# A fifth tile's row sums taken by TensorE, with one PSUM bank used twice an image

## Chip, cores and metric

One core of one Trainium2 chip. The metric is device time in microseconds (us), as the median of the runs; the kernel before takes 2627.83 us (three runs, 2627.7 to 2628.35).

## What is computed

The input x has 16 images of 256 channels and 128 x 128 pixels, float32. It is normalised per channel with the mean and variance over all images and pixels. Three gates are then built: for each of three orientations (over H, over W, over the channels) the maximum and the mean along one axis go through a 7 x 7 convolution and a sigmoid. The output is x plus gamma times the mean of the three gated copies.

```python
def _zpool(z):
    return jnp.stack([z.max(axis=1), z.mean(axis=1)], axis=1)
def _gate(z, w, b):
    return jax.nn.sigmoid(_conv7(_zpool(z), w, b))
mean = x.mean(axis=(0, 2, 3), keepdims=True)
var = x.var(axis=(0, 2, 3), keepdims=True)
x_norm = (x - mean) * jax.lax.rsqrt(var + EPS)
x_norm = x_norm * bn_w.reshape(1, -1, 1, 1) + bn_b.reshape(1, -1, 1, 1)
x1 = jnp.transpose(x_norm, (0, 2, 1, 3))
o1 = jnp.transpose(_gate(x1, wH, bH) * x1, (0, 2, 1, 3))
x2 = jnp.transpose(x_norm, (0, 3, 2, 1))
o2 = jnp.transpose(_gate(x2, wW, bW) * x2, (0, 3, 2, 1))
o3 = _gate(x_norm, wS, bS) * x_norm
return x + gamma * (o1 + o2 + o3) / 3.0
```

Because the mean and variance need all of x, x is read twice. The first phase reads every image once and gathers statistics; the second reads it again, gates it and writes it.

## The kernel before

An image is cut into 16 tiles of 8 rows (`k` is 0 to 15). A tile holds 128 partitions by 2 halves of the channels by 1024 pixels. SBUF (`image`) holds one whole image. SyncE reloads a tile's place for the next image when every engine has read it (lines 296 to 307). The change touches only the first phase, where each engine has a function `sweep1` that goes over the tiles of one image and is repeated for 16 images.

For each image the first phase needs these pools.

- VectorE (line 739) keeps a running maximum over the tiles in PSUM (`gates_ps`), one instruction for each half of a tile. After tile 15 it reduces that maximum over the rows (line 759) and signals `h_maxed`.
- ScalarE (line 564) squares each half with a running sum for the variance, and signals `squared`.
- TensorE turns (transposes against an identity matrix) each row block into `conv_ps`, adding them up: 16 turns a tile, the sum over H (line 885).
- The sum over the 128 pixels of each row (over W) is made in one of two ways. For the tiles in `GROUP` TensorE makes it: `group_w` (line 905) adds 16 more turns into the PSUM banks of `turn_ps`, two tiles a bank, and ScalarE copies a bank to SBUF (`grouped`, line 569) two tiles after the second of them; TensorE then adds each copy into `csum_ps` with a masked matmul (line 895). For the other tiles (`FOLDED`) GpSimd makes it: it adds the two halves of each row (line 472), then the halves of that (line 475), for every second such tile a third time (line 479), and VectorE reduces what is left into `wsum` (line 751).

The folds go through two buffers in turn, `b = i % 2`, where `i` counts the folded tiles of an image. GpSimd waits on `fold_used` before it writes a buffer that VectorE may still have to read (line 470). `GROUP` is tiles 1, 5, 9 and 13, so twelve tiles are folded.

The image ends with a chain over four engines. VectorE signals `h_maxed`; ScalarE multiplies that maximum by a sign (line 573) and signals `pools_ready`; TensorE, which has first waited for ScalarE's last copy and added it (line 895), turns the maxima and the row sums into `csum_ps` and signals `pools_turned`; ScalarE copies the results out (lines 579 and 580), signals `pools_out` and issues a DMA (line 583). Only then does ScalarE square the first tile of the next image. TensorE's next image waits for `pools_out`, VectorE's first fold reduction of the next image for `pools_turned`, and GpSimd's `add_h` (line 405), which stands ahead of its third folded tile, for `pools_out`.

After the last image a short chain makes the statistics, and the second phase starts. The second phase uses none of the changed names apart from the buffers, which are free by then.

Of the kernel before, what the change touches and what calls it, by code (L numbers as in the profile page):

```python
# [8 lines left out]
ACT = mybir.ActivationFunctionType  # L9
# [7 lines left out]
def triple_gate_kernel(nc, x, bn_w, bn_b, w_h, b_h, w_w, b_w, w_s, b_s, gamma, out):  # L17
# [8 lines left out]
    N, C, H, W = x.shape  # L26
    P = 128
    HALVES = C // P
    ROWS = 8
# [18 lines left out]
    UNITS = TILES * HALVES  # L48
# [6 lines left out]
    BANDS = 3 * 2 * TAPS  # L55
    FLIPS = -(-BANDS // 4)
    IDENTS = 11
    GROUP = (1, 5, 9, 13)
    FOLDED = [k for k in range(TILES) if k not in GROUP]
    GROUPED = UNITS // len(GROUP)  # L60
    WIDE = TPX // P
    SLICES = P // ROWS
    MASK_AT = (TILES - 1) * ROWS
# [33 lines left out]
    with ExitStack() as ctx:  # L97
# [10 lines left out]
        image = sb("image", [P, TILES, HALVES, TPX])  # L108
        normed = sb("normed", [P, 2, HALVES, TPX])
# [23 lines left out]
        row_mask = sb("row_mask", [P, MASK_AT + P])  # L133
# [2 lines left out]
        folded = scaled[:, :, :].rearrange("p b (f r w) -> p b f r w", f=HALVES, w=W // 2)  # L136
        fold2 = cmax_b[:, :, :, :, :].rearrange("p f b r c -> p f (b r c)")
        folded2 = fold2.rearrange("p b (f r w) -> p b f r w", f=HALVES, w=W // 4)
        grouped = normed[:, 0, 1, :].rearrange("p (t c) -> p t c", c=C)
        h_total = normed[:, 1, 1, TPX - C:TPX]  # L140
        square_junk = normed[:, 0, 0, :]
        hmax = normed[:, 1, 0, 0:HALVES * W].rearrange("p (f w) -> p f w", w=W)
# [10 lines left out]
        turn_ps = pb("turn_ps", [P, 2, QPX])  # L153
        csum_ps = pb("csum_ps", [P, QPX])
# [30 lines left out]
        w_grouped = sem("w_grouped")  # L185
        grouped_out = sem("grouped_out")
        masked = sem("masked")
        h_added = sem("h_added")
        fold_used = sem("fold_used")
# [46 lines left out]
        def tile(n, k):  # L236
            return n * TILES + k
# [27 lines left out]
        def folds(n, i):  # L265

            return n * len(FOLDED) + i

        def third(i):

            return i % 2 == 1

        def thirds(n, i):
            return n * (len(FOLDED) // 2) + i // 2


        OUT_ROWS = {UP: slice(0, H // 2), LOW: slice(H // 2, H)}
# [94 lines left out]
        def _(pool):  # L372
# [83 lines left out]
            def sweep1(n, first=False):  # L456

                for i, k in enumerate(FOLDED):
                    b = i % 2
                    if first and i == 2:  # L460
                        make_mask()
                    if first and i == 3:
                        make_lines()
                    if first and i == 4:
                        pickers()
                    if not first and i == 2:
                        add_h(n - 1)
                    pool.wait_ge(loaded[k], 16 * (n + 1))
                    if not (first and i < 2):
                        pool.wait_ge(fold_used, folds(n, i) - 1)  # L470
                    px = image[:, k].rearrange("p f (r w) -> p f r w", w=W)
                    pool.tensor_tensor(folded[:, b], px[:, :, :, 0:W // 2], px[:, :, :, W // 2:W],  # L472
                                       ALU.add).then_inc(fold_ready, 2 * HALVES if k - 1 in GROUP else HALVES)
                    pool.wait_ge(fold_ready, tile(n, k + 1) * HALVES)
                    pool.tensor_tensor(folded2[:, b], folded[:, b, :, :, 0:W // 4],  # L475
                                       folded[:, b, :, :, W // 4:W // 2], ALU.add).then_inc(fold2_ready, 1)
                    if third(i):
                        pool.wait_ge(fold2_ready, folds(n, i + 1))
                        pool.tensor_tensor(folded2[:, b, :, :, 0:W // 8], folded2[:, b, :, :, 0:W // 8],  # L479
                                           folded2[:, b, :, :, W // 8:W // 4], ALU.add).then_inc(fold3_ready, 1)  # L480
# [63 lines left out]
        def _(act):  # L544
            with nc.allow_non_contiguous_dma(reason="294 taps, a line for each band matrix; parameters"):

                act.dma_start(taps_in[0:2 * TAPS, :], w_h.rearrange("o i a b -> (o i a) b")).then_inc(tapped, 16)
                for g, src in ((1, w_w), (2, w_s)):
                    for i in range(2):
                        at = (g * 2 + i) * TAPS  # L550
                        act.dma_start(taps_in[at:at + TAPS, :], src[0, i].rearrange("a b -> b a")
                                     ).then_inc(tapped, 16)
                for g, src in enumerate((b_h, b_w, b_s, gamma)):
                    at = BIAS + g if g < 3 else G3
# [3 lines left out]
            def sweep1(n, first=False):  # L558
                for k in range(TILES):
                    act.wait_ge(loaded[k], 16 * (n + 1))  # L560
                    for f in range(HALVES):
                        if not (first and k == 0 and f == 0):
                            act.wait_ge(squared, tile(n, k) * HALVES + f)
                        act.activation(square_junk, image[:, k, f, :], ACT.Square, bias=col(SHIFT, f),  # L564
                                       accum_out=squares[:, n, k, f:f + 1]).then_inc(squared, 1)
                    if k in (GROUP[1] + 2, GROUP[3] + 2):
                        half = int(k > GROUP[2])
                        act.wait_ge(w_grouped, GROUPED * (n * len(GROUP) + 2 * half + 2))
                        act.activation(grouped[:, 2 * half:2 * half + 2].rearrange("p t c -> p (t c)"),  # L569
                                       turn_ps[:, half, :], ACT.Identity).then_inc(grouped_out, 1)  # L570
                act.wait_ge(h_maxed, n + 1)
                for f in range(HALVES):
                    last = act.activation(hmax[:, f], hmax_raw[:, f], ACT.Identity, scale=col(SIGN, f))
                last.then_inc(pools_ready, 1)
                act.wait_ge(pools_turned, n + 1)
                if not first:
                    act.wait_ge(pools_kept, 16 * n)
                    act.wait_ge(h_added, n + 1)
                act.activation(pools[:, 0, :], conv_ps[:, 0:C], ACT.Identity)
                act.activation(pools[:, 1:3, :].rearrange("p a c -> p (a c)"), csum_ps[:, :],  # L580
                               ACT.Identity).then_inc(pools_out, 1)
                act.wait_ge(pools_out, n + 1)
                act.dma_start(kept[n], pools[:, :, :]).then_inc(pools_kept, 16)
# [285 lines left out]
        def _(pe):  # L869
            pe.wait_ge(consts, IDENTS)  # L870

            def turn(dst, src, start=True, stop=True):

                return pe.matmul(dst, src, ident[:, :], start=start, stop=stop, is_transpose=True,  # L874
                                 skip_group_check=True)

            def sweep1(n, first=False):
                for k in range(TILES):
                    pe.wait_ge(loaded[k], 16 * (n + 1))
                    if not first and k == 0:  # L880
                        pe.wait_ge(pools_out, n)
                    for f in range(HALVES):
                        for r in range(ROWS):

                            last = turn(conv_ps[:, f * P:(f + 1) * P], image[:, k, f, r * W:(r + 1) * W],
                                        start=(k == 0 and f == 0 and r == 0),
                                        stop=(k == TILES - 1 and r == ROWS - 1))
                        last.then_inc(h_summed, 1)
                    if k in GROUP:
                        group_w(n, k, first)  # L890
                if first:
                    pe.wait_ge(masked, 3)
                for t, k in enumerate(GROUP):
                    pe.wait_ge(grouped_out, 2 * n + t // 2 + 1)
                    pe.matmul(csum_ps[:, C:2 * C], row_mask[:, MASK_AT - k * ROWS:MASK_AT - k * ROWS + P], grouped[:, t],  # L895
                              start=t == 0, stop=False, skip_group_check=True)
                pe.wait_ge(pools_ready, n + 1)
                pe.wait_ge(fold_used, folds(n + 1, 0))
                for f in range(HALVES):
                    turn(csum_ps[:, f * P:(f + 1) * P], hmax[:, f], start=False)  # L900
                for f in range(HALVES):
                    last = turn(csum_ps[:, C + f * P:C + (f + 1) * P], wsum[:, f], start=False)
                last.then_inc(pools_turned, 1)

            def group_w(n, k, first=False):

                t = GROUP.index(k)
                if not first and t % 2 == 0:
                    pe.wait_ge(grouped_out, 2 * (n - 1) + t // 2 + 1)
                    pe.wait_ge(bands_ready, FLIPS)  # L910
                for f in range(HALVES):
                    at = t % 2 * C + f * P
                    for w in range(WIDE):
                        last = turn(turn_ps[:, t // 2, at:at + P], image[:, k, f, w::WIDE],
                                    start=t % 2 == 0 and f == 0 and w == 0, stop=w == WIDE - 1)
                last.then_inc(w_grouped, GROUPED)

            sweep1(0, True)
            pe.wait_ge(banded, 16)
            for n in range(FLIPS):  # L920
                if n >= 2:
                    pe.wait_ge(bands_ready, n - 1)
                for i, band in enumerate(range(4 * n, min(4 * n + 4, BANDS))):

                    groups = QROWS if band >= 2 * 2 * TAPS else 1
                    for g in range(groups):
                        rows = slice(g * P // groups, (g + 1) * P // groups)
                        last = pe.matmul(turn_ps[rows, n % 2, i * P:(i + 1) * P], bands_flat[:, band, g::groups],
                                         mirror, start=True, stop=True, is_transpose=groups == 1,
                                         skip_group_check=True, tile_position=(0, rows.start))  # L930
# [227 lines left out]
```

## Time and profile before

| | |
|---|---|
| median of three runs | 2627.83 us |
| the profiled execution | 2630.57 us |
| its span, first to last instruction | 2628.8 us |
| last ScalarE copy of image 15 starts | 828.54 us after the span's start |
| busy over the whole span: VectorE, GpSimd, TensorE, ScalarE | 96%, 81%, 77%, 77% |
| mean granted clock of TensorE | 0.755 |

The profile is of one execution. Shares over the whole span mix the two phases, so the first phase has to be read from its own stretches of the trace. Engines are named PE (TensorE), PEld (TensorE's weight loads), DVE (VectorE), ACT (ScalarE), POOL (GpSimd) and SP (SyncE).

### The profile page before, as it was taken

The page shows a single profiled execution, that of the slowest core. Times are in us where ns is not written, and L with a number is a line of the kernel's source. Part 1 is how long each engine was busy: PE and PEld are TensorE (multiplying, and loading weights), DVE is VectorE, ACT ScalarE, POOL GpSimd, SP SyncE. Part 2 cuts the span into 40 slices and gives each one's busy share as a digit, 9 for nine tenths or more (in the row PEclk, how much of TensorE's full clock was granted, in tenths as well). Part 3 has the DMA queues.
Part 4 walks back from the last instruction along what each step waited for, and adds up shares of the span by engine and source line. Part 5 has one row for each costly group of instructions (what it writes and reads, how often), then busy time and mean ns, then how long its engine had stood idle before and what let it go on. Part 6 is the DMA issues. An engine that isn't in the chain of part 4 may idle for free.

```text
span 2628.8 us, 57077 instructions
## 1 busy us (share of the span) xinstructions
PE 2024.1 (77%) x20056; PEld 1401.4 (53%) x20056; DVE 2516.9 (96%) x1822; ACT 2029.5 (77%) x2463; POOL 2121.0 (81%) x1260
## 2 busy tenths in 40 slices
PE   6788788788776777777777776777777777777774
PEld 5688688788776444444444444444444444444441
DVE  6899999999998999999999999999999999999997
ACT  6788888888887677777777777777777777777774
POOL 8999999999997477777777777777777777777776
PEclk9889888889887766667676667776677676677765
DMA  9999999989980299999999999999999999999985
GB/s 334 409 389 358 355 325 353 355 319 359 350 312 12 73 303 317 308 319 312 315 311 309 317 312 318 315 311 317 318 315 313 306 319 319 314 312 312 319 286 212
DMA packets 250029, 810.74 MB, mean 308 GB/s; under 512 B 47866, under 2 KB 53284, under 8 KB 249892
## 3 DMA queue, kind: packets, MB, share of 16 engines
q1 hardware_dynamic: 246488, 802.33, 86.9%
q10 hardware_dynamic: 3404, 6.30, 0.6%
q8 instruction: 121, 1.98, 0.3%
q14 instruction: 16, 0.13, 0.0%
HBM read 532.19 MB, written 276.34 MB: 308 GB/s over the span
## 4 chain that ended last, share of the span: by engine, by line
POOL 50%; issue 27%; DVE 11%; PE 7%; ACT 2%; DMA 1%; POOLq 1%; DVEq 0%; ACTq 0%; SPq 0%
POOL image L516 25%; POOL scaled L472 16%; DVE scaled L840 5%; POOL cmax_b L475 5%; PE conv_ps L971 4%; DVE cmax_b L823 3%; DVE wmax L813 2%; PE turn_ps L874 1%; PE csum_ps L962 1%; PE gates_ps L1082 1%; POOL z_h L492 1%; DMA image<-in_x 1%; POOL gate_ws L507 1%; POOL ws_parts L504 1%; DMA out<-image 1%
## 5 line engine op out<-in xcount | busy, mean ns | idle before, releaser
L516 POOL TENSOR_TENSOR image<-image,scaled 128x1024 f32<-128x1024 f32 x499 | 1177.4, 2362 | 410.4 <-DVE scaled L840 410.4
L658 ACT ACTIVATE scaled<-image,small 128x1024 f32<-128x1024 f32 x502 | 622.5, 1240 | 342.5 <-POOL image L516 341.5
L605 ACT ACTIVATE normed<-image,small 128x1024 f32<-128x1024 f32 x512 | 628.8, 1230 | 38.3 <-DVE cmax_b L823 15.4
L564 ACT ACTIVATE normed<-image,small 128x1024 f32<-128x1024 f32 x512 | 589.3, 1151 | 75.6 <-issue 15.5
L840 DVE TENSOR_TENSOR scaled<-gates_ps,scaled 128x1024 f32<-128x1024 f32 x502 | 601.9, 1199 | 16.1 <-PE gates_ps L1082 7.8
L823 DVE TRANSPOSE_TENSOR_REDUCE cmax_b<-normed 128x64 f32<-128x2048 f32 x256 | 588.8, 2300 | 0.0
L739 DVE SCALAR_TENSOR_TENSOR gates_ps<-image,small,gates_ps 128x1024 f32<-128x1024 f32 x480 | 587.3, 1281 | 0.0
L813 DVE TENSOR_REDUCE wmax<-normed 128x16 f32<-128x2048 f32 x256 | 579.9, 2265 | 3.1 <-ACT normed L605 3.0
L962 PE MATMUL csum_ps<-normed,mean_strip 128*32 128x128 f32 x8192 | 426.2, 344 | 115.0 <-ACT normed L605 111.8
L874 PE MATMUL conv_ps<-ident,image 128*128 128x128 f32 x4096 | 486.7, 281 | 26.1 <-ACT pools L580 14.7
L1082 PE MATMUL gates_ps<-pix,gw_stack 54*128 54x512 bf16 (+2 forms) x1024 | 417.8, 500 | 105.4 <-DVE scaled L840 89.8
L874 PEld LDWEIGHTS conv_ps<-ident,image 128*128 128x128 f32 x4096 | 473.3, 146 | 33.3 <-issue 27.5
L472 POOL TENSOR_TENSOR scaled<-image 128x1024 f32<-128x1024 f32 x192 | 456.3, 2376 | 7.1 <-DMA image<-in_x 6.3
L962 PEld LDWEIGHTS csum_ps<-normed,mean_strip 128*32 128x32 f32 x8192 | 247.5, 132 | 341.3 <-ACT normed L605 198.1
L475 POOL TENSOR_TENSOR cmax_b<-scaled 128x512 f32<-128x512 f32 x192 | 247.4, 1289 | 15.1
L1082 PEld LDWEIGHTS gates_ps<-pix,gw_stack 54*128 54x128 bf16 (+2 forms) x1024 | 62.1, 102 | 264.8 <-DVE scaled L840 162.3
L971 PE MATMUL conv_ps<-z_h,bands 128*128 128x256 f32 x448 | 149.4, 464 | 56.0 <-POOL z_w L495 56.0
L971 PE MATMUL conv_ps<-z_w,bands 128*64 128x128 f32 (+1 forms) x1792 | 183.6, 376 | 4.9 <-ACT gate_h_col L665 4.9
L971 PEld LDWEIGHTS conv_ps<-z_w,bands 128*64 128x64 f32 (+1 forms) x1792 | 153.4, 198 | 57.2 <-issue 57.2
L751 DVE TENSOR_REDUCE wmax<-cmax_b 128x16 f32<-128x512 f32 x192 | 105.4, 549 | 69.8 <-POOL cmax_b L479 37.7
L971 PEld LDWEIGHTS conv_ps<-z_h,bands 128*128 128x128 f32 x448 | 95.3, 227 | 113.4 <-POOL z_w L495 68.4
L895 PE MATMUL csum_ps<-normed,row_mask 128*128 128x256 f32 x128 | 48.7, 518 | 117.9 <-ACT normed L569 117.9
(110 smaller groups left out, 1508.0 us busy)
## 6 DMA issues: line engine op xcount, KB each, us to landing
image<-in_x SPq DMA_DIRECT2D x256, 1024.0 KB, 7.4
out<-image SPq DMA_DIRECT2D x512, 512.0 KB, 4.4
image<-in_x SPq DMA_DIRECT2D x480, 512.0 KB, 4.9
kept_pools<-pools ACTq DMA_DIRECT2D x16, 384.0 KB, 3.2
pools<-kept_pools SPq DMA_DIRECT2D x16, 384.0 KB, 5.5
pix<-via_s SPq DMA_DIRECT2D x240, 12.0 KB
bands<-via_lines SPq DMA_DIRECT2D x1, 2688.0 KB, 12.4
via_s<-ws_parts SPq DMA_DIRECT2D x64, 24.0 KB, 3.3
```

The lines of the kernel that those rows point to most:

```text
L472: pool.tensor_tensor(folded[:, b], px[:, :, :, 0:W // 2], px[:, :, :, W // 2:W], ALU.add).then_inc(fold_ready, 2 * HALVES if k - 1 in GROU ...
L516: pool.tensor_tensor(image[:, r, f, :], image[:, r, f, :], scaled_unit(s, last), ALU.add).then_inc(added, 1)
L564: act.activation(square_junk, image[:, k, f, :], ACT.Square, bias=col(SHIFT, f), accum_out=squares[:, n, k, f:f + 1]).then_inc(squared, 1)
L605: act.activation(normed[:, k % 2, f, :], image[:, k, f, :], ACT.Identity, scale=col(A, f), bias=col(D, f)).then_inc(normed_ready, 1)
L658: act.activation(scaled_unit(s, last), image[:, r, f, :], ACT.Identity, scale=col(A3, f), bias=col(D3, f)).then_inc(scaled_ready, 1)
L739: op = dve.scalar_tensor_tensor(out=gates_ps[:, f, :], in0=image[:, k, f, :], scalar=col(SIGN, f), in1=gates_ps[:, f, :], op0=ALU.mult, op ...
L813: dve.tensor_reduce(wmax[:, :, k * ROWS:(k + 1) * ROWS], normed[:, k % 2].rearrange("p f (r w) -> p f r w", w=W), AX.X, ALU.max).then_inc( ...
L823: dve.tensor_reduce(cmax_b[:, :, :, :, k * QUADS:(k + 1) * QUADS].rearrange("p f b r q -> p f q r b"), normed[:, k % 2].rearrange("p f (q ...
L840: dve.tensor_tensor(unit_px, gates_ps[:, f, :], unit_px, ALU.mult).then_inc(gated, 1)
L874: return pe.matmul(dst, src, ident[:, :], start=start, stop=stop, is_transpose=True, skip_group_check=True)
L962: last = pe.matmul(csum_ps[group, 0:W], window, normed[:, k % 2, f, px:px + W], start=(at == 0 and f == 0), stop=(f == HALVES - 1), tile_p ...
L971: return pe.matmul(conv_ps[rows_to, at:at + cols.stop - cols.start], bands[rows_in, g, tap, rows_out], z[rows_in, i, cols.start + o:cols.s ...
```

## The change

`GROUP` gets a fifth tile (1, 4, 7, 10, 13), so eleven tiles are folded. The fifth grouped tile uses the first bank of `turn_ps` again, after ScalarE has copied the first two tiles out of it. ScalarE makes three copies an image in place of two: after tile 5 (two tiles, 512 columns), after tile 11 (512 columns) and after tile 15 (one tile, 256 columns). The third fold moves from the odd to the even folded tiles, six of eleven. Folded tiles 10 and 0 of two images now use the same buffer one after the other, and GpSimd's wait at folded tile 0 is for all reductions of the image before.

```diff
-    GROUP = (1, 5, 9, 13)
+    GROUP = (1, 4, 7, 10, 13)
     FOLDED = [k for k in range(TILES) if k not in GROUP]
-    GROUPED = UNITS // len(GROUP)
+    GROUPED = (8, 6, 6, 6, 6)
+    COPIES = {GROUP[1] + 1: (0, 1), GROUP[3] + 1: (2, 3), GROUP[4] + 2: (4,)}
+    assert sum(GROUPED) == UNITS
...
-        grouped = normed[:, 0, 1, :].rearrange("p (t c) -> p t c", c=C)
+        grouped = [normed[:, 0, 1, t * C:(t + 1) * C] for t in range(4)] + [normed[:, 1, 1, 0:C]]
...
         def third(i):
-            return i % 2 == 1
+            return i % 2 == 0
         def thirds(n, i):
-            return n * (len(FOLDED) // 2) + i // 2
+            return n * ((len(FOLDED) + 1) // 2) + (i + 1) // 2
...
                     if not (first and i < 2):
-                        pool.wait_ge(fold_used, folds(n, i) - 1)
+                        pool.wait_ge(fold_used, folds(n, i) - (i > 0))
...
-                    if k in (GROUP[1] + 2, GROUP[3] + 2):
-                        half = int(k > GROUP[2])
-                        act.wait_ge(w_grouped, GROUPED * (n * len(GROUP) + 2 * half + 2))
-                        act.activation(grouped[:, 2 * half:2 * half + 2].rearrange("p t c -> p (t c)"),
-                                       turn_ps[:, half, :], ACT.Identity).then_inc(grouped_out, 1)
+                    if k in COPIES:
+                        first_t, last_t = COPIES[k][0], COPIES[k][-1]
+                        act.wait_ge(w_grouped, n * UNITS + sum(GROUPED[:last_t + 1]))
+                        to = grouped[4] if first_t == 4 else normed[:, 0, 1, first_t * C:(last_t + 1) * C]
+                        act.activation(to, turn_ps[:, first_t // 2 % 2, 0:len(COPIES[k]) * C], ACT.Identity
+                                       ).then_inc(grouped_out, 1)
...
                 for t, k in enumerate(GROUP):
-                    pe.wait_ge(grouped_out, 2 * n + t // 2 + 1)
-                    pe.matmul(csum_ps[:, C:2 * C], row_mask[:, MASK_AT - k * ROWS:MASK_AT - k * ROWS + P], grouped[:, t],
+                    pe.wait_ge(grouped_out, len(COPIES) * n + t // 2 + 1)
+                    pe.matmul(csum_ps[:, C:2 * C], row_mask[:, MASK_AT - k * ROWS:MASK_AT - k * ROWS + P], grouped[t],
                               start=t == 0, stop=False, skip_group_check=True)
...
             def group_w(n, k, first=False):
                 t = GROUP.index(k)
-                if not first and t % 2 == 0:
-                    pe.wait_ge(grouped_out, 2 * (n - 1) + t // 2 + 1)
+                if not first and t == 0:
+                    pe.wait_ge(grouped_out, len(COPIES) * n)
                     pe.wait_ge(bands_ready, FLIPS)
+                if t == 4:
+                    pe.wait_ge(grouped_out, len(COPIES) * n + 1)
                 for f in range(HALVES):
                     at = t % 2 * C + f * P
                     for w in range(WIDE):
-                        last = turn(turn_ps[:, t // 2, at:at + P], image[:, k, f, w::WIDE],
+                        last = turn(turn_ps[:, t // 2 % 2, at:at + P], image[:, k, f, w::WIDE],
                                     start=t % 2 == 0 and f == 0 and w == 0, stop=w == WIDE - 1)
-                last.then_inc(w_grouped, GROUPED)
+                last.then_inc(w_grouped, GROUPED[t])
```

## Rows read from the trace of the kernel before

**Rows 1.** Busy time by stretch: stretch, length, PE, PEld, DVE, ACT, POOL, clock, DMA, GB/s.
```profile
450.00:500.00 50.00, 41.86 (x344) 40.14 (x343) 46.57 (x47) 42.16 (x71) 48.59 (x32) 0.90 0.94 346
```

**Rows 2.** Waits, 300 to 700 us (8 images): total us, times, longest.
```profile
PE csum_ps L895 <- ACT normed L569: 58.2, 8, 7.9
DVE wmax L751 <- POOL cmax_b L479: 17.9, 16, 1.5
...
ACT normed L573 <- DVE normed L759: 12.8, 8, 1.7
```

**Rows 3.** Timeline of POOL, a late image: start, length, engine, line, operation.
```profile
436.44 2.41 POOL L472 TENSOR_TENSOR scaled<-image 128x1024 f32<-128x1024 f32 x1
...
441.00 2.39 POOL L472 TENSOR_TENSOR scaled<-image 128x1024 f32<-128x1024 f32 x1
...
444.71 2.38 POOL L472 TENSOR_TENSOR scaled<-image 128x1024 f32<-128x1024 f32 x1
...
486.46 2.39 POOL L472 TENSOR_TENSOR scaled<-image 128x1024 f32<-128x1024 f32 x1
```

**Rows 4.** Timeline of ACT, image 2 and the start of image 3.
```profile
132.68 1.16 ACT L564 ACTIVATE normed<-image,small 128x1024 f32<-128x1024 f32 x1 [1.20 <-issue]
...
153.17 1.15 ACT L564 ACTIVATE normed<-image,small 128x1024 f32<-128x1024 f32 x1
...
157.61 1.16 ACT L564 ACTIVATE normed<-image,small 128x1024 f32<-128x1024 f32 x1 [0.22 <-ACT normed L564]
...
176.51 0.58 ACT L569 ACTIVATE normed<-turn_ps 128x512 f32<-128x512 f32 x1
...
180.10 0.38 ACT L579 ACTIVATE pools<-conv_ps 128x256 f32<-128x256 f32 x1 [2.43 <-PE csum_ps L874]
...
182.10 1.15 ACT L564 ACTIVATE normed<-image,small 128x1024 f32<-128x1024 f32 x1 [1.13 <-issue]
```

**Rows 5.** Timeline of PE, end of image 2 and start of image 3.
```profile
166.72 1.03 PE L895 MATMUL csum_ps<-normed,row_mask 128*128 128x256 f32 x4
177.14 2.07 PE L895 MATMUL csum_ps<-normed,row_mask 128*128 128x256 f32 x4 [9.39 <-ACT normed L569]
179.01 0.63 PE L874 MATMUL csum_ps<-ident,normed 128*128 128x128 f32 x2
...
181.12 5.95 PE L874 MATMUL conv_ps<-ident,image 128*128 128x128 f32 x32 [1.05 <-ACT pools L580]
186.90 1.94 PE L874 MATMUL turn_ps<-ident,image 128*128 128x128 f32 x16
188.67 1.58 PE L874 MATMUL conv_ps<-ident,image 128*128 128x128 f32 x13
```

**Rows 6.** Timeline of DVE, a late image.
```profile
441.07 0.42 DVE L751 TENSOR_REDUCE wmax<-cmax_b 128x16 f32<-128x256 f32 x1 [0.80 <-POOL cmax_b L479]
441.41 4.85 DVE L739 SCALAR_TENSOR_TENSOR gates_ps<-image,small,gates_ps 128x1024 f32<-128x1024 f32 x4
446.18 0.68 DVE L751 TENSOR_REDUCE wmax<-cmax_b 128x16 f32<-128x512 f32 x1
...
474.33 2.35 DVE L759 TENSOR_REDUCE normed<-gates_ps 128x128 f32<-128x1024 f32 x2
```

**Rows 7.** Timeline of PE, end of a late image, after a shorter pause.
```profile
475.09 2.08 PE L895 MATMUL csum_ps<-normed,row_mask 128*128 128x256 f32 x4 [6.72 <-ACT normed L569]
```

**Rows 8.** PE by stretch of 2 us: busy, granted clock, DMA share, GB/s.
```profile
183.00:185.00 2.00, 2.00 (x12) 0.50 1.03 413
...
189.00:191.00 2.00, 2.00 (x21) 1.00 0.82 223
```

**Rows 9.** Timeline of ACT: first square of image 1, last copy of image 15.
```profile
82.99 1.15 ACT L564 ACTIVATE normed<-image,small 128x1024 f32<-128x1024 f32 x1
...
828.54 0.38 ACT L579 ACTIVATE pools<-conv_ps 128x256 f32<-128x256 f32 x1 [1.28 <-PE csum_ps L874]
```

**Rows 10.** Waits, 0 to 190 us.
```profile
ACT normed L573 <- DVE normed L759: 19.2, 1, 19.2
```

## The prediction

> **What bounds the kernel now.** The change is in the first phase, so I read that alone, and ask of each engine two things: does it idle, and for whom.
>
> I began with the busy time by stretch. In 50 us of the steady part GpSimd is busy 48.59 us, VectorE 46.57, ScalarE 42.16, TensorE 41.86 [rows 1]. GpSimd has nothing left; it sets the pace. The timeline of GpSimd gives the price of its work: a tile folded three times takes 441.00 - 436.44 = 4.56 us, one folded twice 444.71 - 441.00 = 3.71, and the same tile comes again 50.02 us later [rows 3]. The period of an image is thus 50.0 us.
>
> The waits say who follows. VectorE waits for GpSimd's folds. TensorE waits 58.2 / 8 = 7.3 us an image for ScalarE's last copy. ScalarE waits only 12.8 / 8 = 1.6 us an image, for VectorE's final maximum [rows 2]. So although ScalarE looks idle for 7.8 of 50 us by its busy time, most of that is not slack: it lies in the chain at the end of the image, which ScalarE has to go through before it may square again.
>
> What ScalarE takes when nobody holds it up can be read in the early images, before GpSimd becomes the bound. In image 2 ScalarE waits for no VectorE: its wait at the end is for TensorE alone. From the first square of image 2 to that of image 3 it takes 182.10 - 132.68 = 49.42 us [rows 4]. **This is the number that decides.** ScalarE's own circle is only 0.6 us shorter than GpSimd's.
>
> **The change part by part.**
>
> GpSimd loses one tile folded twice (six stay folded three times, five in place of six twice): -3.71 us an image [rows 3], so 46.3. It gains a wait at the image's end. Folded tiles 10 and 0 share a buffer, so tile 0 starts only after VectorE's reduction of tile 15; if VectorE is on time that is one reduction of 0.42 us [rows 6] and the signals, some 0.5 in all: 46.8. Behind this wait are queued all folds of the next image.
>
> VectorE loses one reduction of 0.68 us. Its work is 16 tiles at 4.77 / 2 = 2.39 us (446.18 - 441.41 for two tiles), six reductions at 0.34, five at 0.68 and the final 2.35, together 38.2 + 2.0 + 3.4 + 2.4 = 46.0 us [rows 6].
>
> TensorE gains 16 turns and one masked matmul. Sixteen turns take 188.67 - 186.90 = 1.77 us and the four instructions of two masked matmuls 1.03, so one takes about 0.5 [rows 5]. That is 2.3 us, and they lie in the pause of 7.3 us that TensorE has before ScalarE's last copy [rows 2]: nothing on the path. If that cover were gone, these 2.3 us an image, or 34 in all, would come on the path. Two matmuls move ahead of the pause with it.
>
> A rule of the Trainium skill speaks against adding turns: "TensorE: Matmul & The Clock Gate", Part 4: PE-mode transpose, has transposes not bring the array to its full clock, and some 275 ns for one. By that page the 16 turns would cost an estimated 4.4 us, which is still less than the pause. The trace disagrees: in turns alone the granted clock reads 1.00 of 2.4 GHz [rows 8], and one starts every 0.11 us [rows 5].
>
> ScalarE gets a third copy, and its last copy shrinks from 512 to 256 columns. Now its circle, step by step.
> - Squares: 15 of them take 153.17 - 132.68 = 20.49 us, 1.366 each. The stretch from 153.17 to 157.61 has three squares and one copy: 4.44 - 4.10 = 0.34 us for a copy between squares [rows 4]. From the first square to the start of the last copy it is 176.51 - 132.68 = 43.83; with one more copy between, 44.17.
> - Last copy: 256 columns out of PSUM take 0.38 (the copy of the pools has that size) in place of 0.58 [rows 4].
> - From the end of the copy TensorE runs the masked matmuls (0.05 us after it), now one in place of two. The two start at 177.14 and the next turn at 179.01, 1.87 us; half is 0.94. It is the slow figure, at half the clock, and after a pause of 6.72 us it was also 2.08 [rows 7], so I take it for the pause of some 6 us that is left. The turns and the hand back take 180.10 - 179.01 = 1.09 [rows 4, 5]. Together 2.08 in place of 3.01.
> - ScalarE's copies of the pools, its DMA issue and the way back to the first square: 182.10 - 180.10 = 2.00 [rows 4], unchanged.
>
> The sum is 44.17 + 0.38 + 2.08 + 2.00 = 48.63 us. GpSimd (46.8) and VectorE (46.0) are below it, so **ScalarE's circle is the new period**: the 3.71 us taken from GpSimd bring 1.4 us.
>
> SyncE's reload of a tile keeps its place; its count for a grouped tile is only rewritten. At 48.63 us an image the loads need 346 x 50.0 / 48.63 = 356 GB/s, and the trace shows 413 in a stretch [rows 8]. The wait for ScalarE's first copy ahead of the fifth group costs nothing: that copy comes after tile 5, the group at tile 13. The second phase is untouched.
>
> **The sum.** Image 0 is bound by GpSimd: ScalarE waits 19.2 us at its end [rows 10]. With one tile less GpSimd is done 3.71 us earlier, and VectorE's reductions are close behind, so the first square of image 1 moves from 82.99 [rows 9] to 79.3. From there to image 15's copy of the pools it is 15 periods less the 2.00 us after it. Before: 828.54 + 2.00 - 82.99 = 747.6, or 49.84 a period [rows 4, 9]. After: 15 x 48.63 = 729.5. That is 18.1 us there and 3.7 in image 0, 21.8 together. The profiled execution took 2630.57 us with a span of 2628.8; it becomes 2608.8, and the span 2607.0. The median of the runs shown, 2627.83, lies 2.7 lower, and so does the prediction: **2606.0 us**.
>
> Bounds of the unknown terms. The third copy has nothing beside it that could hide it, so it costs no less than 0; I take 0.34, the nearest row, and 0.58, its whole length, as the upper end: -5.1 to +3.6 us over 15 images. The masked matmul at the chain's head: at the full clock one takes 0.5 in place of 0.94, but ScalarE's sign step of the maxima then ends last, which leaves a gain of about 0.3, -4.5 us; if nothing is saved there, +14. Image 0: from 0 to a little more than one tile, +3.7 to -1. That makes 2598 to 2622.
>
> **The rivals.**
>
> *GpSimd's whole saving arrives.* The period is 46.8 and the time 2606.0 - 15 x 1.83 = 2578.5. It needs ScalarE to run its circle 1.8 us faster than the chain's rows allow; image 2, where nobody held it, speaks against it. 4%.
>
> *The chain doesn't shorten.* If TensorE's way from the last copy to its turns stays at 3.01, the period is 49.56 and the time 2620. For it: the pause before, and so the low clock, may be as long as now. Against it: half the instructions are gone from it. 9%, half of it within 0.2% of before.
>
> *The shared fold buffer takes back what the tile gave.* Eleven is odd, so GpSimd meets its own buffer at every image's end. If VectorE's reduction of tile 15 came 3.2 us late, the loop of the two would again be 50.0 and only image 0 would gain, 2624. Against it: VectorE has 2.6 us to spare in a period of 48.6. 6%.
>
> *Slower: TensorE comes late to ScalarE's first copy.* The copy now stands after tile 5 and waits for the group of tile 4, one tile behind it, where there were two. The place is ScalarE, after 12 squares: 182.10 + 12 x 1.366 = 198.5. TensorE needs the turns of tiles 0 to 4 and of groups 1 and 4; the first 32 run at half the clock and are done when the next start at 186.90, and 80 more at 0.111 make 195.8 [rows 4, 5]. It is early by 2.7 us. Should the granted clock stay at 0.50 through them, at 5.78 / 32 = 0.181 a turn, they end at 201.4 and ScalarE stalls 2.9 us in every image: period 51.5, and 15 x 2.9 = 43 us more than forecast, 2649. It decides from a stall of 1.4 us, that is, with TensorE some 4.1 us later than by the rows, about 60 of the 80 turns at the low clock. Against it: in these stretches the clock is back at 1.00 [rows 8]. The page named above would be its reason. 7%.
>
> **How the numbers follow.** The forecast, with its bounds, gets 74%. A measurement of this kernel can tell about 0.2%, 5.3 us, from no change. Faster by more than that: 74 + 4 + 5 (half of the chain rival, rounded up) = 83%. Within: 4 + 6 = 10%. Slower: 7%. The range of 2598 to 2622 holds the forecast and most of the second rival, about 8 in 10.
>
> **What would show it.** In the profile after: GpSimd's share of the first phase below 0.97 and a wait of GpSimd, for VectorE or for the copied pools, that wasn't there; ScalarE's wait for VectorE's final maximum gone in all images but the first, with its wait for TensorE at the image's end near 1.5 us; 48.6 us between the first squares of two images; one slow masked matmul after the last copy; no wait of ScalarE ahead of its copies. Wrong would be: a wait of ScalarE at line 569's copies (the slower rival), GpSimd still busy without a gap, or a period outside 48.1 to 49.2.

## The result and the profile after

The changed kernel takes 2596.84 us (median of four runs, 2594.02 to 2601.8), the kernel before 2628.09 beside it. The ratio is 0.9882, interval 0.9865 to 0.9899: 1.2% faster, 31 us. The forecast was 21.8 us less. The sign and the order of size were right, but 2596.84 lies 1.2 us under the range, which began at 2598.

The profiled execution of the changed kernel took 2598.08 us, with a span of 2596.3. First the busy time of a late stretch, which answers to [rows 1]: stretch, length, PE, PEld, DVE, ACT, POOL, clock, DMA, GB/s.

```profile
450.00:500.00 50.00, 45.19 (x373) 44.06 (x372) 47.73 (x48) 44.35 (x75) 47.25 (x30) 0.93 0.97 362
```

GpSimd is down from 48.59 to 47.25 of 50 us, and it now has waits. ScalarE, VectorE and TensorE are all busier: an image takes less time, and ScalarE and TensorE also have more to do in it. The waits from 300 to 700 us, against [rows 2], say who waits for whom (total us, times, longest):

```profile
PE csum_ps L898 <- ACT normed L572: 36.2, 9, 5.3
DVE wmax L754 <- PE csum_ps L877: 18.0, 8, 2.9
POOL scaled L474 <- DVE wmax L754: 13.2, 9, 1.8
...
ACT pools L582 <- PE csum_ps L877: 7.3, 8, 1.6
```

Read it from the bottom. ScalarE's wait for VectorE's final maximum is gone; it waits for TensorE alone. VectorE waits for the end of that same chain, and GpSimd waits for VectorE. Everybody waits for a circle that ScalarE and TensorE close. One image of it, on ScalarE, against [rows 4]:

```profile
368.94 1.15 ACT L566 ACTIVATE normed<-image,small 128x1024 f32<-128x1024 f32 x1 [1.10 <-issue]
...
383.98 1.15 ACT L566 ACTIVATE normed<-image,small 128x1024 f32<-128x1024 f32 x1
385.12 0.58 ACT L572 ACTIVATE normed<-turn_ps 128x512 f32<-128x512 f32 x1
385.60 1.14 ACT L566 ACTIVATE normed<-image,small 128x1024 f32<-128x1024 f32 x1
...
412.96 0.36 ACT L572 ACTIVATE normed<-turn_ps 128x256 f32<-128x256 f32 x1
413.22 0.68 ACT L576 ACTIVATE normed<-normed,small 128x128 f32<-128x128 f32 x2
414.73 0.39 ACT L582 ACTIVATE pools<-conv_ps 128x256 f32<-128x256 f32 x1 [0.82 <-PE csum_ps L877]
...
416.70 1.15 ACT L566 ACTIVATE normed<-image,small 128x1024 f32<-128x1024 f32 x1 [1.10 <-issue]
```

There is no pause between the squares and none ahead of the copies. The circle is 416.70 - 368.94 = 47.76 us long. Its one wait on another engine is the 0.82 us for TensorE. In the image before, the same wait is longer:

```profile
319.20 0.38 ACT L582 ACTIVATE pools<-conv_ps 128x256 f32<-128x256 f32 x1 [1.58 <-PE csum_ps L877]
...
321.18 1.15 ACT L566 ACTIVATE normed<-image,small 128x1024 f32<-128x1024 f32 x1 [1.11 <-issue]
```

On TensorE the two ends of an image are, with line 898 the masked matmul after the last copy:

```profile
317.09 1.22 PE L898 MATMUL csum_ps<-normed,row_mask 128*128 128x256 f32 x2 [5.01 <-ACT normed L572]
318.11 0.63 PE L877 MATMUL csum_ps<-ident,normed 128*128 128x128 f32 x2
318.53 0.63 PE L877 MATMUL csum_ps<-ident,wmax 128*128 128x128 f32 x2
...
365.61 0.70 PE L898 MATMUL csum_ps<-normed,row_mask 128*128 128x256 f32 x2 [3.79 <-ACT normed L572]
366.27 0.43 PE L877 MATMUL csum_ps<-ident,normed 128*128 128x128 f32 x2
366.54 0.38 PE L877 MATMUL csum_ps<-ident,wmax 128*128 128x128 f32 x2
```

and TensorE by stretches of 2 us shows the clock (stretch, length, busy, granted clock, DMA share, GB/s):

```profile
316.00:318.00 2.00, 0.91 (x2) 0.50 1.03 387
...
365.00:367.00 2.00, 1.31 (x6) 1.00 1.01 383
```

After a pause of 5.01 us the chain ran at 0.50 of the clock, 1.2 GHz; after one of 3.79 us it ran at 1.00, 2.4 GHz. All three steps are shorter, the turns as well as the masked matmul, and ScalarE's wait falls from 1.58 to 0.82 us. Over the fifteen images after the first, the pauses lie in order of the clock behind them: seven of 3.62 to 3.79 us with the whole chain at the full clock, four of 4.00 to 4.38 with a part of it, four of 4.67 to 6.08 with the whole chain at half.

Where the 32.5 us between the two spans came from, by the first square of image 1 and the last copy of the pools in each profile:

```profile
78.89 1.15 ACT L566 ACTIVATE normed<-image,small 128x1024 f32<-128x1024 f32 x1
...
798.19 0.38 ACT L582 ACTIVATE pools<-conv_ps 128x256 f32<-128x256 f32 x1 [1.24 <-PE csum_ps L877]
```

| stretch | before | after | less by | forecast |
|---|---|---|---|---|
| to the first square of image 1 | 82.99 | 78.89 | 4.1 | 3.7 |
| from there to the last copy of the pools | 745.55 | 719.30 | 26.25 | 18.1 |
| from there to the end of the span | 1800.26 | 1798.11 | 2.15 | 0 |

Nothing shows the last line to be the change's. In the ten profiles of this study that stretch takes from 1792.8 to 1800.3 us, with no order by what was done to the first phase; the kernel before gave 2625.05 to 2631.42 us over the runs beside the experiments.

### The profile page after: what moved, and what is told of

It reads as the page before. It is cut to its first block, busy times and chain, and to the rows that moved or that the text cites. A ratio compares the mean times of both kernels' runs of the same rounds, so it can differ in the third digit from the quotient of the medians.

```text
span 2596.3 us, 57560 instructions
## 1 busy us (share of the span) xinstructions
PE 2054.0 (79%) x20344; PEld 1438.6 (55%) x20344; DVE 2495.5 (96%) x1806; ACT 2030.0 (78%) x2479; POOL 2068.4 (80%) x1228
## 3 DMA queue, kind: packets, MB, share of 16 engines
q8 instruction: 121, 1.98, 0.3%
## 4 chain that ended last, share of the span: by engine, by line
issue 39%; POOL 30%; DVE 11%; PE 9%; ACT 8%; ACTq 1%; POOLq 1%; DMA 0%; DVEq 0%; SPq 0%
POOL image L518 25%; ACT normed L566 6%; DVE scaled L843 5%; PE conv_ps L976 5%; DVE cmax_b L826 3%; DVE wmax L816 2%; PE csum_ps L967 1%; PE gates_ps L1087 1%; PE turn_ps L877 1%; POOL z_h L494 1%; ACTq L566 1%; POOL gate_ws L509 1%; POOL ws_parts L506 1%; POOL scaled L474 1%; PE csum_ps L898 1%
## 5 line engine op out<-in xcount | busy, mean ns | idle before, releaser
L877 PE MATMUL conv_ps<-ident,image 128*128 128x128 f32 x4096 | 501.9, 286 | 24.6 <-ACT pools L583 14.7
L877 PEld LDWEIGHTS conv_ps<-ident,image 128*128 128x128 f32 x4096 | 487.0, 149 | 30.1 <-issue 26.4
L474 POOL TENSOR_TENSOR scaled<-image 128x1024 f32<-128x1024 f32 x176 | 418.9, 2380 | 28.0 <-DVE wmax L754 21.7
L477 POOL TENSOR_TENSOR cmax_b<-scaled 128x512 f32<-128x512 f32 x176 | 227.0, 1290 | 13.8
L877 PE MATMUL turn_ps<-ident,image 128*128 128x128 f32 x1280 | 155.6, 275 | 0.0
L877 PEld LDWEIGHTS turn_ps<-ident,image 128*128 128x128 f32 x1280 | 148.8, 192 | 0.0
```

## The experiments

Two questions were open. Is ScalarE's circle the bound, as the prediction said, and is the surplus in it TensorE's clock? The theory says yes to both. The rivals: the surplus has another cause, or another wait holds the image near 48 us. For each run the table further down gives the start of the last copy of the pools, which leaves the second phase out, and the mean period over images 2 to 15, worked out as the time between image 1's copy of the pools and image 15's, over 14.

**Fill TensorE's pause, 24 turns.**

```diff
                 for t, k in enumerate(GROUP):
+                    if t == 4 and not first:
+                        for _ in range(24):
+                            turn(turn_ps[:, 1, C:C + P], ident[:, :], start=False)
                     pe.wait_ge(grouped_out, len(COPIES) * n + t // 2 + 1)
```

> The changed kernel, with 24 turns of the identity matrix added on TensorE in the pause ahead of its last masked matmul (into the half of a PSUM bank that is already copied out). Theory: ScalarE's circle is the period, and what the forecast missed is that TensorE's turns after the last copy run at the full clock in about half of the images, 47.75 us against 48.5. Filling 2.7 us of the pause keeps the clock up in every image: all periods near 47.75, ScalarE's wait for TensorE 0.82 us in each, time about 2592, 4 to 5 us below the changed kernel, and less spread between runs. Rival: the clock has no part in it and added turns cost nothing or add time: 2597 or more.

It took 2594.82 us (ratio 0.9872, interval 0.9855 to 0.9888) and the spread of four runs was 2.5 us in place of 7.8. The median lies 2.0 us under the changed kernel's, where 4 to 5 were expected, and the intervals of the two overlap. The periods were still mixed: in eleven of fifteen images the wait was 0.82 us, in two some 1.26 and in two 1.58. The filling was too small. After the shortest of its pauses, 1.1 to 1.8 us in five images, TensorE also started the next image at the full clock (32 turns in 3.52 us), came to its pause earlier and waited longer there, 3.97 to 4.03 us. Behind these five pauses of nearly one length the chain ran once at the full clock, twice in part and twice at half:

```profile
218.94 0.70 PE L901 MATMUL csum_ps<-normed,row_mask 128*128 128x256 f32 x2 [4.03 <-ACT normed L572]
...
602.61 1.22 PE L901 MATMUL csum_ps<-normed,row_mask 128*128 128x256 f32 x2 [4.00 <-ACT normed L572]
```

So the length of the pause alone does not decide the clock behind it; what else does stays open. Right in direction, inconclusive on "every image"; hence the second, larger filling.

**Fill it with 42 turns.**

```diff
-                        for _ in range(24):
+                        for _ in range(42):
```

> The changed kernel with 42 turns of the identity matrix in TensorE's pause, in place of the 24 of the run before it, which left pauses of up to 4.0 us and 1.58 us of wait in two images of fifteen. Theory: with the pause under 2 us the clock stays up in every image; every period of ScalarE is 47.75 us with a wait of 0.82, and the last copy of the pools starts at 793.3 us (798.2 in the changed kernel). Rival: the clock at the image's end is not what sets the period; periods stay mixed between 47.75 and 48.5, or grow where the added turns last into the chain.

ScalarE's wait was 0.82 us in all fifteen images and every period from image 4 on between 47.75 and 47.78. The last copy of the pools started at 792.70 us, 793.3 expected. The waits from 300 to 700 us:

```profile
PE csum_ps L901 <- ACT normed L572: 18.1, 9, 2.0
...
ACT pools L582 <- PE csum_ps L877: 7.4, 9, 0.8
```

and one chain of it on TensorE, with the 42 turns of the identity ahead:

```profile
497.99 4.75 PE L877 MATMUL turn_ps<-ident 128*128 128x128 f32 x42
504.74 0.70 PE L901 MATMUL csum_ps<-normed,row_mask 128*128 128x256 f32 x2 [2.00 <-ACT normed L572]
505.41 0.43 PE L877 MATMUL csum_ps<-ident,normed 128*128 128x128 f32 x2
```

With 630 turns that compute nothing the first phase of the profiled execution is 5.5 us shorter (798.19 - 792.70). The median, 2594.20 us (0.9869, 0.9853 to 0.9885), lies 2.6 us below the changed kernel's, and the intervals of the two overlap, so the medians alone don't tell them apart. The second phase's own spread, and another share of fast chains in the executions without a profile, may both have a part in that; neither is shown.

**Take work away from TensorE.**

```diff
-                    for w in range(WIDE):
+                    wide = 1 if t >= 3 else WIDE
+                    for w in range(wide):
                         last = turn(turn_ps[:, t // 2 % 2, at:at + P], image[:, k, f, w::WIDE],
-                                    start=t % 2 == 0 and f == 0 and w == 0, stop=w == WIDE - 1)
+                                    start=t % 2 == 0 and f == 0 and w == 0, stop=w == wide - 1)
```

> The changed kernel with 28 of 32 turns of the fourth and fifth grouped tile left out (their row sums over W are then wrong), so that TensorE has 3.1 us less to do and its pause grows to 7 us. Theory: less work makes the image longer: the clock is down in every chain, the wait for TensorE is 1.58 and the period 48.5 in all images, the last copy of the pools starts at 804.5 us, 6 us later than in the changed kernel. Rival: TensorE's work only costs time or nothing, so that leaving it out gives 798 us or less.

With 28 turns fewer an image the last copy of the pools came at 804.16 us, 804.5 expected: 6.0 us later than in the changed kernel. The time was 2604.39 us (0.9906, 0.9886 to 0.9926). Every period from image 3 on was 48.50 to 48.54 and every wait 1.58:

```profile
PE csum_ps L898 <- ACT normed L572: 61.7, 8, 8.4
...
ACT pools L582 <- PE csum_ps L877: 12.7, 8, 1.6
```

The time lies above the changed kernel's, 2602.67 us being the shorter of two runs here and 2601.8 the longest of four there. An engine that waited 4 us an image was given less to do, waited 7.7 (61.7 / 8), and the kernel became slower. With the run before, this settles the clock's part: always up 47.76, always down 48.51, the changed kernel between them.

**Fill the pause of the kernel before.**

```diff
                 for t, k in enumerate(GROUP):
+                    if t == 2 and not first:
+                        for _ in range(50):
+                            turn(turn_ps[:, 0, C:C + P], ident[:, :], start=False)
                     pe.wait_ge(grouped_out, 2 * n + t // 2 + 1)
```

> The kernel before, with 50 turns of the identity matrix added on TensorE in the pause ahead of its second pair of masked matmuls. Theory: GpSimd is the bound there from image 5 on, so a faster chain at the image's end gives nothing but some 0.8 us in the early images: 2627, all late periods still 50.0. Rival: the chain at the image's end with its slow clock was the bound of the kernel before too: 0.76 us less in each of 15 images, 2617.

The time was 2628.51 us, ratio 1.0002 (0.9992 to 1.0013). In six of the eleven images from image 5 on the wait for TensorE fell to between 0.82 and 0.89, and their mean period stayed 50.0. GpSimd was the bound there; the same chain cost nothing. (Its profiled execution had a span of only 2621.5 us; its last copy of the pools was at 828.67, so those 7 us are all in the second phase.)

**Take 2.3 us from ScalarE, in both kernels.**

```diff
-                        act.activation(square_junk, image[:, k, f, :], ACT.Square, bias=col(SHIFT, f),
+                        px = TPX // 2 if k in (8, 9) else TPX
+                        act.activation(square_junk[:, 0:px], image[:, k, f, 0:px], ACT.Square, bias=col(SHIFT, f),
```

> The changed kernel, squaring only half of the columns of tiles 8 and 9, so that ScalarE has 4 x 0.57 = 2.3 us less to do in an image (the variance leaves those columns out). Theory: ScalarE's circle falls to 45.5 to 46.2, below the loop of GpSimd and VectorE, which the prediction puts at 46.8; the period becomes that, and the time 2577 to 2580. Rival: ScalarE is not the bound, another wait holds the image at 48: time within 3 us of the changed kernel.

> The kernel before, with the same half of the squares of tiles 8 and 9 left out. Theory: GpSimd is the bound, ScalarE only in images 1 to 4: 2625 to 2628, late periods still 50.0. Rival: ScalarE was the bound of the kernel before: 2.3 us less in each image, 2594.

The changed kernel went to 2577.99 us in its one run, 18.9 less than its median; the kernel before, also in one run, to 2627.57, no change. So ScalarE bounds the one and not the other. The changed one's mean period was 46.87, and the waits from 300 to 700 us show the loop that was under it:

```profile
ACT pools L583 <- PE csum_ps L878: 9.9, 9, 1.3
...
DVE wmax L755 <- POOL cmax_b L481: 6.3, 9, 0.7
POOL scaled L474 <- DVE wmax L755: 5.4, 9, 0.6
```

GpSimd waits 0.60 us an image for VectorE's reduction of tile 15 (the shared fold buffer; the prediction had some 0.5 for it), VectorE 0.7 for a fold. On GpSimd, the first fold of an image and the same one an image later:

```profile
539.71 2.35 POOL L474 TENSOR_TENSOR scaled<-image 128x1024 f32<-128x1024 f32 x1 [0.60 <-DVE wmax L755]
...
586.77 2.35 POOL L474 TENSOR_TENSOR scaled<-image 128x1024 f32<-128x1024 f32 x1 [0.60 <-DVE wmax L755]
```

586.77 - 539.71 = 47.06 us, where the prediction put the loop at 46.8.

**A version that takes ScalarE's DMA issue, and the wait ahead of it, out of the circle.**

```diff
                     sp.dma_start(image[:, k], x_t[n, k]).then_inc(loaded[k], 16)
+                sp.wait_ge(pools_out, n)
+                sp.dma_start(kept[n - 1], pools[:, :, :]).then_inc(pools_kept, 16)
...
+            sp.wait_ge(pools_out, N)
+            sp.dma_start(kept[N - 1], pools[:, :, :]).then_inc(pools_kept, 16)
             sp.wait_ge(pools_kept, 16 * N)
...
-                act.wait_ge(pools_out, n + 1)
-                act.dma_start(kept[n], pools[:, :, :]).then_inc(pools_kept, 16)
```

> The changed kernel with the DMA of the kept pools issued by SyncE, at the end of its reloads of an image, in place of ScalarE; ScalarE's wait for its own copies goes with it. Theory: ScalarE's circle is the bound, and this takes the 1.0 us between the copy of the pools and the next square out of it: 46.75 to 47.5 a period, by the clock; the loop of GpSimd and VectorE, 47.0 in the run with half squares, is then as long. Last copy of the pools at 783 to 788 us, time 2583. Rival: that stretch is not on the path, and the time stays at 2597.

It takes 2580.86 us, 0.9816 (0.98 to 0.9833), with nothing left out: 16 us below the changed kernel. The stretch from the copy of the pools to the next square was 1.98 us; on ScalarE it now reads

```profile
593.18 0.38 ACT L586 ACTIVATE pools<-conv_ps 128x256 f32<-128x256 f32 x1 [1.58 <-PE csum_ps L879]
593.46 0.59 ACT L587 ACTIVATE pools<-csum_ps 128x512 f32<-128x512 f32 x1
593.94 1.15 ACT L570 ACTIVATE normed<-image,small 128x1024 f32<-128x1024 f32 x1
```

0.76 us. The expectation counted 1.0 for it and it was 1.2; the last copy of the pools came at 780.79 us, somewhat before the 783 to 788 expected. Its periods run from 46.52 to 47.46.

**The same with the 42 turns.**

> The run before with the 42 turns as well. Theory: ScalarE's circle falls to 46.75 in every image, below the 47.0 of GpSimd and VectorE, so these two set the period and the clock gives next to nothing more: last copy of the pools 782 to 785 us. Rival: ScalarE is still the bound and the 0.76 us are won in each image that was slow, 5 us or more below the run before.

2579.35 us, 0.981 (0.9794 to 0.9827); last copy of the pools 780.03 us, just below the 782 to 785 expected. Every wait for TensorE but one is 0.82, and yet against the run before only 0.8 us is won in the first phase. The first periods are 46.52 to 46.54, ScalarE's own; from image 8 on they are 47.01 to 47.07, GpSimd and VectorE's, the length that the run with half squares showed, and the waits of these two on each other from 300 to 700 us are as long as there, some 0.7 and 0.6 us an image:

```profile
DVE wmax L756 <- POOL cmax_b L485: 6.6, 9, 0.7
...
POOL scaled L478 <- DVE wmax L756: 5.4, 9, 0.6
```

The rival (5 us or more) falls. The two medians can't be told apart.

| kernel | last copy of the pools, us | mean period, us | median, us |
|---|---|---|---|
| before | 828.54 | 49.85 | 2628.09 |
| before, pause filled | 828.67 | 49.93 | 2628.51 |
| before, fewer squares | 826.84 | 49.83 | 2627.57, one run |
| changed, less work for TensorE | 804.16 | 48.52 | 2604.39 |
| changed | 798.19 | 48.06 | 2596.84 |
| changed, 24 turns | 795.75 | 47.94 | 2594.82 |
| changed, 42 turns | 792.70 | 47.78 | 2594.20 |
| changed, SyncE's DMA | 780.79 | 46.86 | 2580.86 |
| changed, SyncE's DMA, 42 turns | 780.03 | 46.87 | 2579.35 |
| changed, fewer squares | 778.94 | 46.87 | 2577.99, one run |

## Why the prediction was right or wrong

**The bound before.** Right. Taking 2.3 us from ScalarE, or filling TensorE's pause, left the kernel before where it was.

**ScalarE's circle as the new period.** Right, and settled from both sides: ScalarE relieved, the changed kernel falls by 19 us; 1.2 us taken from the end of the circle, by 16. Its length was forecast well for an image with a slow chain, 48.63 for 48.51; the mean, 48.06, lies just under the 48.1 below which the prediction would have called itself wrong.

**The loop of GpSimd and VectorE.** Right: 46.8 forecast, 47.06 measured once ScalarE was out of the way, with the wait for the shared buffer at 0.60 where 0.5 was put. That rival had no part in the changed kernel; GpSimd's longer wait of 1.4 to 1.8 us there is ScalarE's pace handed on by VectorE.

**ScalarE's squares and copies.** Nearly. From the first square to the start of the last copy it was 412.96 - 368.94 = 44.02 us, 44.17 forecast. A copy between squares cost 385.60 - 383.98 - 1.37 = 0.25, not 0.34. The 0.34 was a misreading: in the trace before, the square behind the copy starts at 154.79, which is 154.79 - 153.17 - 1.37 = 0.25 too, and the other 0.09 lies two squares later, at the wait of 0.22 ahead of 157.61 in [rows 4].

**The masked matmul at the chain's head.** This is the step that failed: "It is the slow figure, at half the clock [...] so I take it for the pause of some 6 us that is left", and with it the bound that the full clock would give "a gain of about 0.3". The pause was mis-sized. The prediction's own numbers were a pause of 7.3 and 2.3 us of new work; the period's shortening, some 1.9 us, comes off the pause too, since TensorE's work doesn't shrink with it, while the shorter chain gives a little back. It measured 36.2 / 9 = 4.0 us from 300 to 700 us, and 3.62 to 6.08 over all fifteen images. The clock was up after some of these pauses and down after others, so that the images of one execution differ: ScalarE waited 0.82 us in seven, between 1.04 and 1.48 in four, and 1.58 in four, where the prediction had a slow masked matmul in every one. And the price of the clock was mis-sized: it acts on the turns behind the masked matmul as well (0.43 and 0.38 in place of 0.63 each), so the full clock is worth 1.58 - 0.82 = 0.76 us an image and not 0.3.

**The sum.** The surplus over the forecast is 32.5 - 21.8 = 10.7 us of span. The clock is 7 x 0.76 = 5.3 and the four middle images 1.3; a period with a slow chain was 48.51 and not 48.63, 15 x 0.12 = 1.8; image 0 gave 0.4 more; 2.15 is the second phase, which no run explains. That makes 11.0. The range was also narrower than its terms: the lower ends that the prediction names add up to 5.1 + 4.5 + 1 = 10.6 us under the forecast, 2595.4, and the upper to 3.6 + 14 + 3.7 = 21.3 over it, 2627.3; it says 2598 to 2622 without saying how it came there.

**The slower rival.** It did not come about: ScalarE waits nowhere ahead of its copies. After a fast chain the clock fell at the start of the next image instead, some 6.6 us for 32 turns in several late images where the prediction had 5.95. It did not stay down for the turns behind these, as the rival had it: in the image that starts at 368 us the granted clock was 0.51 from 368 to 374 us and 1.00 from 374.5 to 381. TensorE's lead over ScalarE's first copy was enough.

**Turns and the clock.** With 42 turns, and nothing else, in the pause, the chain behind it ran at the full clock in all fifteen images. The Trainium skill's "TensorE: Matmul & The Clock Gate", Part 4: PE-mode transpose, states that transposes do not bring TensorE to its full clock. The trace does not agree: from 498 to 502 us, in these turns alone, the granted clock reads 1.00, as it does in [rows 8]. Pauses of 1.5 to 2.1 us (42 turns) left every chain at the full clock, pauses of 6.8 us and more (less work) left every one at half, and the engine is not the bound. The Trainium skill's advice in the same page's section "Why this matters for your kernels", to avoid idle gaps between bursts of matmuls, agrees with these runs.

## What to carry to other kernels

When a bound is relieved, look for the circle under it: the time that another engine needs from one of its own instructions to the same one an image later, read where nobody holds it up, bounds the gain. An engine with a pause can still sit on such a circle by a few short instructions at its end, and what it does in the pause can set the clock at which those run; when the period shrinks, the pause shrinks with it. A DMA issue between two instructions of the bounding engine, with the wait for the data that it sends, is a cheap thing to move: here the two were worth 1.2 us in each of 15 images.

## What the hardware showed that was not expected

Filler work made the first phase shorter and less work made it longer, by 5.5 and 6.0 us in the profiled executions. In the changed kernel the chain ran at full clock after a pause of 3.79 us and at half after one of 5.01, and with 24 turns at full clock after one of 4.03 and at half after one of 4.00; the images of one execution differed without any difference in their instructions.

The second phase's length varies by itself, and its tail shows one thing that differs. An addition on VectorE with both operands in SBUF runs beside GpSimd's additions. In the kernel before the last of them was

```profile
2616.44 4.64 POOL L516 TENSOR_TENSOR image<-image,scaled 128x1024 f32<-128x1024 f32 x2 [2.29 <-DVE scaled L840]
...
2618.75 3.42 DVE L858 TENSOR_TENSOR image<-image,normed 128x1024 f32<-128x1024 f32 x1
```

and in the changed kernel, same code,

```profile
2584.91 5.73 POOL L518 TENSOR_TENSOR image<-image,scaled 128x1024 f32<-128x1024 f32 x2 [2.30 <-DVE scaled L843]
...
2587.22 1.22 DVE L861 TENSOR_TENSOR image<-image,normed 128x1024 f32<-128x1024 f32 x1
```

Here VectorE's addition took 1.22 us and GpSimd's two were 1.1 us longer; there VectorE's took 3.42. The Trainium skill's "GPSIMD Engine Reference", section Key points, says that GpSimd shares its SBUF interfaces with VectorE and that the two contend where VectorE has two SBUF inputs; the rows agree, as either VectorE's addition takes 2.2 us more or GpSimd's two take 1.1. What part this has in the 2.15 us of the table is not shown. Over the ten profiles this last addition took 1.22 or 1.23 us where the second phase's stretch was 1792.8 to 1798.3 us long, 3.06 where it was 1796.7 to 1797.4, and 3.42 where it was 1799.0 and 1800.3; so it goes with the two longest, but does not order the others.
